# Attention on 8 cores: Q's projection from the same normalized input as K and V, and another order ahead of the tile loop

**Profile.** One profiled execution on the slowest core, in us unless ns is written; L12 is line 12 of the kernel. 1 busy time (PEld: TensorE's weight loads), 2 busy tenths in 40 slices (PEclk: granted clock), 3 DMA queues, 4 the chain that ended last, 5 costly groups with the idle time before them and its releaser, 6 DMA issues.

```text
span 260.1 us, 7449 instructions; the slowest of 8 cores (258.2 to 260.1 us)
## 1 busy us (share of the span) xinstructions
PE 221.8 (85%) x3152; PEld 137.2 (53%) x3152; DVE 222.1 (85%) x459; ACT 140.0 (54%) x233; POOL 154.0 (59%) x145
## 2 busy tenths in 40 slices
PE   0979989999996997979889678979785999989693
PEld 0437744454553655655555545565544566666372
DVE  2594877989998469999999999999999999998942
ACT  1122030149018386787856585676855696795630
POOL 9201026116372846776866586766876888888860
PEclk9999999998898899999999999999999999999979
DMA  7955160022000000000000000000001101011012
GB/s 173 286 191 147 64 204 0 0 68 93 3 0 3 0 5 0 6 0 3 3 0 3 0 4 0 5 1 3 3 0 43 40 4 40 5 40 43 0 45 81
DMA packets 5248, 10.45 MB, mean 40 GB/s; under 512 B 736, under 2 KB 2784, under 8 KB 5216
## 3 DMA queue, kind: packets, MB, share of 16 engines
q1 hardware_dynamic: 5216, 9.98, 12.3%
HBM read 7.88 MB, written 2.10 MB: 38 GB/s over the span
## 4 chain that ended last, share of the span: by engine, by line
DVE 48%; POOL 20%; PE 12%; issue 10%; ACT 6%; DMA 3%; SPq 0%; DVEq 0%; ACTq 0%; POOLq 0%
POOL RA L833 11%; DVE KT L668 6%; DVE TS L619 5%; DVE RA L639 4%; POOL RA L838 4%; DVE XQ L619 4%; DVE total L653 4%; ACT E L428 3%; PE pair L251 3%; DMA XR<-xr 3%; DVE RB L641 2%; DVE o_sums L699 2%; DVE RB L640 2%; DVE bn L520 2%; POOL KZ L845 2%
## 5 line engine op out<-in xcount | busy, mean ns | idle before, releaser
L448 ACT ACTIVATE C<-pair 32x512 f32<-32x512 f32 x62 | 40.9, 660 | 36.1 <-PE pair L310 35.6
L296 PE MATMUL pair<-wq_sb,XN 128*128 128x512 f32 x128 | 59.7, 609 | 0.0
L833 POOL TENSOR_TENSOR RA<-RA,RB 128x512 f32<-128x512 f32 x32 | 40.6, 1276 | 24.8 <-DVE RB L641 24.8
L438 ACT ACTIVATE V<-VT 32x512 f32<-32x512 f32 x64 | 40.2, 628 | 10.6 <-DVE VT L660 9.6
L838 POOL TENSOR_TENSOR RA<-RA,peak 128x512 f32<-128x512 f32 x32 | 33.9, 1060 | 10.1 <-DVE peak L649 10.1
L296 PEld LDWEIGHTS pair<-wq_sb,XN 128*128 128x128 f32 x128 | 23.5, 192 | 26.0 <-issue 24.4
L389 ACT ACTIVATE XN<-X,norm 128x256 f32<-128x256 f32 (+1 forms) x36 | 21.8, 659 | 28.0 <-DVE norm L513 28.0
L341 PE MATMUL pair<-o_sb,wl_sb 128*128 128x256 f32 x128 | 32.8, 400 | 0.3 <-DVE o_sb L779 0.3
L258 PE MATMUL pair<-ones 128*128 128x512 f32 x48 | 25.7, 682 | 7.0 <-DMA XR<-xr 7.0
L328 PE MATMUL pair<-C,QT 128*32 128x68 f32 x1024 | 21.5, 235 | 9.8 <-issue 7.8
L328 PEld LDWEIGHTS pair<-C,QT 128*32 128x32 f32 x1024 | 18.8, 112 | 16.6 <-issue 13.7
(11 more groups left out here) (68 smaller groups left out, 343.3 us busy)
## 6 DMA issues: line engine op xcount, KB each, us to landing
XR<-xr SPq DMA_DIRECT2D x8, 306.0 KB, 7.9
X<-x SPq DMA_DIRECT2D x4, 512.0 KB, 4.7
y<-lin_sb SPq DMA_DIRECT2D x7, 256.0 KB, 2.5
wq_sb<-wq SPq DMA_DIRECT2D x2, 768.0 KB, 4.3
w_sb<-w SPq DMA_DIRECT2D x1, 640.0 KB, 8.6
wl_sb<-wl SPq DMA_DIRECT2D x2, 256.0 KB, 4.6
w_sb<-w SPq DMA_DIRECT2D x1, 256.0 KB, 2.7
rope_sb<-rope SPq DMA_DIRECT2D x1, 256.0 KB, 4.5
```

What stands on the lines that cost most here:

```text
L296: last = pe.matmul(kv_pair[t.t][:, u * BANK:(u + 1) * BANK], XN[t.batch][:, k, t.j * C + u * P:t.j * C + (u + 1) * P], wq_sb[:, t.layer, k ...
L438: last = act.activation(V4[rows, tb], VT[t.t % 2][rows], ACT.Copy)
L448: last = act.activation(C4[rows, cg, :, 0:D].rearrange("p a e b -> p a b e"), CT[rows, :].rearrange("p (s b e) -> p b s e", s=S, b=TB), AC ...
L833: pool.tensor_tensor(ra, ra, RB[w][t.t % 2][:], ALU.add).then_inc(add_done[w], 1)
```

**Starting point.**

| | before |
|---|---|
| time, median of 3 runs | 263.94 us (263.04 to 265.86) |
| the profiled execution: its time / span of its slowest core | 262.07 us / 260.1 us |
| spans of the 8 cores | 258.2 to 260.1 us |
| TensorE busy | 221.8 us (85%) |
| VectorE busy | 222.1 us (85%) |
| ScalarE busy | 140.0 us (54%) |
| GpSimd busy | 154.0 us (59%) |
| chain that ended last: VectorE / GpSimd / TensorE / issue / ScalarE / DMA | 48 / 20 / 12 / 10 / 6 / 3% |

**Reference program.**

```python
x = x + L0_conv(_gn(x))        # 3x3 convolution in 8 groups, output channels permuted
x = x + L1_conv(_gn(x))        # 1x1 convolution, 256 to 256
x = x + L2_conv(_gn(x), 16)    # attention, 16 heads of 16
x = x + L3_conv(_gn(x), 16)    # attention, other weights

# an attention layer, xt is (b, 1024 tokens, 256)
qkv = (xt @ w_qkv.T).reshape(b, n, n_heads, 3 * d_head)
q, k, v = jnp.split(qkv, 3, axis=-1)
q = softmax(_rope(q), axis=-1) * scale
k = softmax(_rope(k), axis=-2)                  # over the 16 heads of the token
context = einsum('bnhd,bnhe->bnde', k, v)       # 16 x 16 for each token
o = einsum('bnhd,bnde->bnhe', q, context)
o = transpose(o, (0, 1, 3, 2)).reshape(b, c, hh, ww)
out = einsum('bchw,oc->bohw', o, w_lin) + b_lin
```

**Change tried.** XQ and VectorE's attention_input are gone. Q is multiplied from XN: for each of four column groups, the tokens g, g+4, g+8, ... are loaded as 32 columns with a stride of four, so each 128-column load with its matmul becomes four loads of 32 columns, each with a matmul of the same 256 columns of weights. ScalarE now waits for q as well before it overwrites XN for the second layer. Ahead of the loop the third tile no longer has banks of its own, context and attend of the first tile are moved in front of the loop, the clock-keeping matmuls of round 0 are gone, and the statistics of the second image are interleaved with the first tiles' work.

```diff
@@ -111,8 +111,6 @@
 
         XN = [sb(f"XN{b}", [P, CH, N]) for b in range(B)]
 
-        XQ = [sb("XQ0", [P, CH, N])[:], TS[:]]
-
         RA, RB = ([[sb(f"{n}{w}{i}", [P, U, C]) for i in range(2)] for w in (Q, KEY)] for n in ("RA", "RB"))
         E = [sb(f"E{i}", [P, U, C]) for i in range(2)]
         peak = sb("peak", [P, 2, 2, U, HEADS])
@@ -137,9 +135,8 @@
         QB, CT, SPARE, W = banks[2:6]
         OT = pairs[3]
 
-        kv_pair = [pairs[2 if t.t == 2 else 0] for t in TILES]
-        q_bank = [banks[6] if t.t == 2 else SPARE if late_input(t) else QB for t in TILES]
-        KV = [pair[:].rearrange("p (u w n) -> p u w n", u=U, w=2) for pair in kv_pair]
+        q_bank = [SPARE if late_input(t) else QB for t in TILES]
+        KV = pairs[0][:].rearrange("p (u w n) -> p u w n", u=U, w=2)
 
         xr_loaded = [[sem(f"xr_loaded{b}{q}") for q in range(PIECES)] for b in range(B)]
         x_loaded = [[sem(f"x_loaded{b}{m}") for m in range(CH)] for b in range(B)]
@@ -156,7 +153,7 @@
         aggr_done, fold_done, mv_done = sem("aggr_done"), sem("fold_done"), sem("mv_done")
         ve_done, rstd_done, shift_done, norm_ready = sem("ve_done"), sem("rstd_done"), sem("shift_done"), sem("norm_ready")
         xn1_done, l1_done, l1_sum = sem("xn1_done"), sem("l1_done"), sem("l1_sum")
-        xn_act, xn_dve, kv_done, q_done = sem("xn_act"), sem("xn_dve"), sem("kv_done"), sem("q_done")
+        xn_done, kv_done, q_done = sem("xn_done"), sem("kv_done"), sem("q_done")
         rot_done = (sem("rotq_done"), sem("rotk_done"))
         vt_done, v4_done = sem("vt_done"), sem("v4_done")
         add_done = (sem("addq_done"), sem("addk_done"))
@@ -267,33 +264,30 @@
             pe.wait_ge(ts_done[1], B)
             keep_clock(8)
 
-            def bank_free(t, *done):
-
-                if t.t == 2:
-                    pe.wait_ge(l1_sum, B * 4)
-                elif t.t:
-                    for d in done:
-                        pe.wait_ge(d, 2 if t.t == 3 else t.t)
-
             def q(t):
-                pe.wait_ge(xn_dve, t.t + 1)
+
+                pe.wait_ge(xn_done, t.t + 1)
                 if late_input(t):
                     pe.wait_ge(rot_done[KEY], t.t - 1)
-                else:
-                    bank_free(t, rot_done[Q])
+                elif t.t:
+                    pe.wait_ge(rot_done[Q], t.t)
                 for u in range(U):
                     for k in range(CH):
-                        last = pe.matmul(q_bank[t.t][:, u * C:(u + 1) * C],
-                                         XQ[t.batch][:, k, t.j * C + u * P:t.j * C + (u + 1) * P],
-                                         wq_sb[:, t.layer, k, 0:C], start=k == 0, stop=k == CH - 1)
+                        tokens = XN[t.batch][:, k, t.j * C + u * P:t.j * C + (u + 1) * P].rearrange("p (r g) -> p g r", g=TB)
+                        for g in range(TB):
+                            last = pe.matmul(q_bank[t.t][g * SQ:(g + 1) * SQ, u * C:(u + 1) * C], tokens[:, g],
+                                             wq_sb[:, t.layer, k, 0:C], start=k == 0, stop=k == CH - 1,
+                                             tile_position=(0, g * SQ))
                 last.then_inc(q_done, 1)
 
             def kv(t):
-                pe.wait_ge(xn_act, t.t + 1)
-                bank_free(t, rot_done[KEY], vt_done)
+                pe.wait_ge(xn_done, t.t + 1)
+                if t.t:
+                    pe.wait_ge(rot_done[KEY], t.t)
+                    pe.wait_ge(vt_done, t.t)
                 for u in range(U):
                     for k in range(CH):
-                        last = pe.matmul(kv_pair[t.t][:, u * BANK:(u + 1) * BANK],
+                        last = pe.matmul(pairs[0][:, u * BANK:(u + 1) * BANK],
                                          XN[t.batch][:, k, t.j * C + u * P:t.j * C + (u + 1) * P],
                                          wq_sb[:, t.layer, k, C:3 * C], start=k == 0, stop=k == CH - 1)
                 last.then_inc(kv_done, 1)
@@ -315,7 +309,7 @@
                 if t.t:
                     pe.wait_ge(o_turned, t.t)
                 else:
-                    pe.wait_ge(rot_done[Q], 3)
+                    pe.wait_ge(l1_sum, B * 4)
                 pe.wait_ge(qt_done, t.t + 1)
                 pe.wait_ge(ctx_done, t.t + 1)
                 if t.t == LAST:
@@ -332,9 +326,6 @@
             def linear(t):
                 if t.t:
                     pe.wait_ge(w_done, t.t)
-                else:
-                    pe.wait_ge(rot_done[KEY], 3)
-                    pe.wait_ge(vt_done, 3)
                 pe.wait_ge(o_done, t.t + 1)
                 for m in range(CH):
                     for u in range(U):
@@ -348,25 +339,22 @@
             q(first)
             pointwise(1)
             kv(second)
+            context(first)
             q(second)
+            attend(first)
             kv(third)
             q(third)
             pe.wait_ge(attn_loaded[Bs], 16 * 2)
-            for t in TILES:
-                n2, p = t.t and tile(t.t + 2), tile(t.t - 1)
+            for t in TILES[1:]:
+                n2, p = tile(t.t + 2), tile(t.t - 1)
                 context(t)
-                if t.t == 0:
-                    keep_clock(2, banks[7])
-                if p:
-                    linear(p)
+                linear(p)
                 if t.t == LAST - 1:
                     keep_clock(2)
                 if n2:
                     q(n2)
                 attend(t)
-                if t.t == 0:
-                    keep_clock(3, CT)
-                elif t.t == LAST - 1:
+                if t.t == LAST - 1:
                     keep_clock(1)
                 elif t.t == LAST:
                     keep_clock(2)
@@ -410,12 +398,13 @@
                     e = EV["conv1", t.batch]
                 else:
                     act.wait_ge(kv_done, t.t - LAYER + 1)
+                    act.wait_ge(q_done, t.t - LAYER + 1)
                     e = EV[A, t.batch]
                 act.wait_ge(norm_ready, e + 1)
                 for m in range(CH):
                     last = normalize(e, t.batch, XN[t.batch][:, m, t.j * C:(t.j + 1) * C].rearrange("p (c g) -> p c g", g=TB),
                                      X[:, t.batch, m, :].rearrange("p (c j g) -> p j c g", j=TOK4, g=TB)[:, t.j], m)
-                last.then_inc(xn_act, 1)
+                last.then_inc(xn_done, 1)
 
             def exp(t, w):
                 act.wait_ge(sub_done[w], t.t + 1)
@@ -463,19 +452,18 @@
 
             def soften(t):
                 spread_v(t, (0, 1))
-                if t.t != 1:
-                    exp(t, KEY)
+                exp(t, KEY)
                 spread_v(t, (2, 3))
                 exp(t, Q)
 
-            attention_input(TILES[0])
+            for t in TILES[0:2]:
+                attention_input(t)
             pointwise_input(1)
-            for t in TILES[1:TOK4]:
+            for t in TILES[2:TOK4]:
                 attention_input(t)
             act.wait_ge(zeros_done, ZEROS)
             act.wait_ge(attn_loaded[A], 16 * 4)
             soften(TILES[0])
-            exp(TILES[1], KEY)
             for t in TILES:
                 n1, n2, n3, p = tile(t.t + 1), tile(t.t + 2), tile(t.t + 3), tile(t.t - 1)
                 spread_context(t)
@@ -608,22 +596,8 @@
             for m in range(CH):
                 trade(1, m)
 
-            def attention_input(t):
-
-                if t.layer == Bs:
-                    dve.wait_ge(q_done, t.t - LAYER + 1)
-                e = EV["conv1" if t.layer == A else A, t.batch]
-                dve.wait_ge(norm_ready, e + 1)
-                for m in range(CH):
-
-                    last = dve.tensor_scalar(
-                        XQ[t.batch][:, m, t.j * C:(t.j + 1) * C].rearrange("p (u g r) -> p u g r", u=U, g=TB),
-                        X[:, t.batch, m, :].rearrange("p (u r j g) -> p j u g r", j=TOK4, u=U, g=TB)[:, t.j],
-                        norm[:, e, 0, m:m + 1], norm[:, e, 1, m:m + 1], ALU.mult, ALU.add)
-                last.then_inc(xn_dve, 1)
-
             def rotate(t, w):
-                src = q_bank[t.t].rearrange("p (u n) -> p u n", u=U) if w == Q else KV[t.t][:, :, 0, :]
+                src = q_bank[t.t].rearrange("p (u n) -> p u n", u=U) if w == Q else KV[:, :, 0, :]
                 ra, rb = RA[w][t.t % 2][:], RB[w][t.t % 2][:]
                 cos, sin = (rope_sb[:, w, t.j, :, k, :] for k in range(2))
                 if w == Q:
@@ -658,7 +632,7 @@
                 if t.t >= 2:
                     dve.wait_ge(v4_done, t.t - 1)
                 dve.transpose(VT[t.t % 2][:].rearrange("p a e b -> p e a b"),
-                              KV[t.t][:, :, 1, :].rearrange("p u (e h) -> p e u h", e=D)).then_inc(vt_done, 1)
+                              KV[:, :, 1, :].rearrange("p u (e h) -> p e u h", e=D)).then_inc(vt_done, 1)
 
             def transpose_k(t):
                 if t.t >= 2:
@@ -713,64 +687,57 @@
             gn_fold(EV["conv1", 0])
```

(63 more changed lines are left out.)

**Estimate beforehand.** VectorE was taken to set the loop's pace, with TensorE bounding it after the change. From 264 us, 9.6 us in the loop and 6 us ahead of it left 248.4 us; predicted 248.5 us, range 242 to 256.

**After the run.** Run time went down by 7.0%.

| | before | after |
|---|---|---|
| median | 264.9 us (263.04 to 266.92, 4 runs) | 250.64 us (245.15 to 255.44, 4 runs) |
| ratio of the times | 1 | 0.9297 (95% interval 0.9183 to 0.9412) |
| the profiled execution: time / span of its slowest core | 262.07 / 260.1 us | 245.98 / 243.9 us |
| span of core 4, the one read below in both traces | 260.1 us | 239.9 us |
| TensorE / VectorE busy | 221.8 / 222.1 us | 215.5 / 198.1 us |

The change is faster: 0.0703 x 264.9 = 18.6 us (interval 15.6 to 21.6). The median after holds two executions in which one die ran at a lower clock; such executions occurred with both kernels, and every ratio here leaves them out.

A forecast was written before the change was run, and what follows sets the result against it.

The forecast's parts named there:

- VectorE's round of 9.46 us: In the tile loop, removing the 1.94 us input of Q cuts VectorE's need per tile from 11.40 to 9.46 us.
- Q on four column groups costs TensorE no more, about 2.0 us: In the loop, Q's 32 instructions on four column groups take about 2.0 us, against 1.97 us for today's 8.
- The strongest way to the other side: In the loop, only two column groups run together: Q 3.8 us, period 12.4 us, 270 us total; slower had chance 0.08.
- A round of 10.6 us, from 10.1 us of matmuls and 0.5 us of gaps: In the loop, TensorE's 10.1 us of matmuls per tile plus some 0.5 us of gaps make the period about 10.6 us.
- Twelve rounds of 11.40 us, 0.8 us saved on each, 9.6 us: In the loop, each of twelve periods falls from 11.40 to about 10.6 us, saving 0.8 us each, about 9.6 us.
- TensorE sets the new round: In the loop, once VectorE's input of Q is gone, TensorE bounds the period at about 10.6 us.
- Ahead of the loop 6 us; the third tile's K rotated at 80.5 us, the fourth's at 92 us: Ahead of the loop, the new order puts these rotations near 80.5 and 92 us, saving about 6 us.
- 4.33 us of clock-keeping matmuls: Ahead of the loop, between the third and fourth tiles' K rotations, 4.33 us of clock-keeping matmuls stand on the chain.

**Why the prediction was right, and where its terms were off.**

The main cause of the outcome is VectorE's occupancy. A round of the tile loop runs from one tile's rotation of K to the next; in the first layer it took 11.4 us, VectorE was busy for 11.2 of them, and about 2 us of that wrote a second copy of the input for Q. With Q multiplied from the input of K and V the round fell to 10.12 us. With that write put back into the changed kernel and read by nobody, the round was 11.42 us again and the ratio to the kernel before went from 0.9314 to 0.9836. Three rounds in which the kernel before had no such write gained nothing: 10.89, 10.88 and 10.09 us before, 11.12, 11.12 and 10.13 us after. Q's change alone saved 13.3 us, the new order ahead of the loop alone 4.6 us, both together 18.0 us; on one core read in detail, core 4, it was 17.0, 6.8 and 20.2 us, since the two overlap ahead of the loop.

- **VectorE's round of 9.46 us** (11.40 less the 1.94 us of the write): right; 9.39 us busy.
- **Q on four column groups costs TensorE no more, about 2.0 us**: right, 1.97 us against 1.97. One of the 8 instructions of before took 1.97 / 8 = 0.246 us, so by this estimate 32 with the same 256 columns one after another would have taken 7.9 us; all four groups ran at once. The strongest way to the other side, two groups at a time and 3.8 us, did not come about. The Trainium skill, "TensorE: Matmul & The Clock Gate", section "Why this matters for your kernels", says that small-M matmuls placed on distinct column groups run concurrently; the trace agrees, with the factor of 7.9 / 1.97 = 4.0.
- **A round of 10.6 us, from 10.1 us of matmuls and 0.5 us of gaps**: the direction right, both parts too large. The 10.1 us came from a stretch of 13.5 us that held more than one round; two whole rounds of the same layer held 9.93 and 9.96 us of matmuls, and after the change 9.9. The 0.5 us of gaps were worked out from no row. The round is 10.12 us with one gap of 0.2 us. Changing from tiles of 128 columns to tiles of 32 and back showed no gap of its own.
- **Twelve rounds of 11.40 us, 0.8 us saved on each, 9.6 us**: two errors against each other. On core 4 the twelve rounds from tile 3 to tile 15 (tiles counted from 0) saved 11.1 us, and only five had been 11.4 us long. The first of these saved 0.8 us, the other four 1.3 each. The two rounds that start a new image of the second layer, 14.33 and 13.67 us before, saved 2.1 and 2.6 us. Two in the last image, 10.61 us before, saved 0.5 us each. The three without a write saved nothing.
- **TensorE sets the new round**: only half right. With half of Q's matmuls taken out of the changed kernel, TensorE was busy for 0.87 us less per round and the round stayed at 10.11 us, with TensorE waiting 1.09 us for the transposed Q ahead of attend. A ring through both engines is as long as TensorE's own work: K and V multiplied (3.65 us), then VectorE's two rotations, V's transpose, K's peak and Q's transpose, then attend, which stands ahead of the next K and V in TensorE's order. The changed kernel shows it as the 0.23 us by which attend waits for the transposed Q. So the chain's line "PE 74%" names an engine of which the part outside the ring, Q above all, was not worth shortening alone. What a shorter ring would give was not measured.
- **Ahead of the loop 6 us; the third tile's K rotated at 80.5 us, the fourth's at 92 us**: near, at 79.98 and 91.40 us on core 4, where the fourth tile starts 7.1 us earlier than before. On the eight cores it was 4.4 to 7.2 us. The prediction pointed at 4.33 us of clock-keeping matmuls (their results are used by nothing) on the chain there. Taken out of the kernel before, they gave nothing (ratio 1.0051, 1.0009 to 1.0093): on core 4 the granted clock from 80 to 90 us was 0.50, the lower level of 1.2 GHz, where it had been 0.83, with TensorE idle for 3.93 and 2.51 us ahead of two of its groups, and the matmuls behind took up to 1.9 times as long. The Trainium skill, "TensorE: Matmul & The Clock Gate", section "What's actually happening", lists 1.2 GHz as the state of an idle TensorE; the trace agrees. In the changed kernel TensorE has real work in that stretch, 9.82 of 10 us, and keeps a clock of 1.00 without help. Which move of the order does how much was not taken apart.
- **Not foreseen**: 2.0 us behind the last rotation on core 4. Its context and linear there took 1.78 and 2.93 us before, at granted clocks of 0.77 to 0.80, and 1.18 and 1.99 us after, at 1.00. The other cores bear it out, in one execution of each kernel. In the 16 us that hold this work (240 to 256 us before, 222 to 238 us after) cores 2, 3, 4 and 7 went from a clock of 0.89 to 1.00 and gained 1.4 to 2.4 us behind the last rotation; cores 0, 1, 5 and 6 kept the clock they had and gained at most 0.5 us. Core 5, the slowest after, is one of those that stayed at 0.89. Why the clock held on some cores and not on others stays open.

Predicted was 248.5 us. Measured were a median of 250.64 us and a ratio that makes it 264.9 - 18.6 = 246.3 us, both inside 242 to 256. The cause and the direction were right, but that the sum came so close is luck in part: its parts were all low on core 4 (9.6 us against 11.1 in the loop, 6 against 7.1 ahead of it, nothing against 2.0 behind it), and the slowest core, which sets the time, gained less than core 4.

**What to carry to other kernels.**

A layout that one engine makes for another can often be had from the reader's own addressing: a weight load that takes every fourth column into its own column group replaced 2 us of copying per tile at no cost to TensorE. Before counting on the full cost of a removed step, look for what is next, also among rings that pass through two engines by program order: an engine that is 98% busy and holds the chain can still be tied with such a ring, and an experiment that takes out some of its work outside the ring tells. Sum round by round, and count in which rounds the removed step really stood: here the rounds of one loop gave from 2.6 us down to nothing.

**What the runs showed of the hardware that was not expected.**

- 32-column float32 loads with a stride of four tokens cost nothing that shows: 32 loads and 32 matmuls of 256 columns took 1.97 us, the time of 8 and 8 on the full array.
- TensorE went from context (32-column tiles) to linear (128) to Q (32) without a visible gap, in 1.11, 1.93 and 1.90 us back to back.
- Leaving five matmuls out whose results nobody used made the kernel before 0.5% slower (0.1 to 0.9%): without them the granted clock from 80 to 90 us was 0.50 to 0.61 on the eight cores.
- Behind the last rotation the granted clock of a 16 us stretch was 0.89 on seven cores of the kernel before and on three of the changed one, and the four cores on which it rose to 1.00 needed 1.4 to 2.4 us less there.
